# Attention with distance terms: the 96 contraction rows ordered by width first, by part second

## The edit

Row d of product g moves from partition 16 g + d to partition 6 d + g, in the tables, the queries, the keys and the row forms of q and k alike. The table in DRAM gets the same order, so that its window is still read as 96 rows. A load of one product writes 16 partitions that lie six apart. Sizes, counts, order and waits of the transfers stay as they were, and so do all matmuls.

```diff
@@ project
-   sp.dma_start(scratch["tables"][way, g * DH:(g + 1) * DH, :].rearrange("d (c j) -> (d c) j", j=WIDE),
+   sp.dma_start(scratch["tables"][way, :, g, :].rearrange("d (c j) -> d c j", j=WIDE),
                 wide_parts[way * P // 2:(way + 1) * P // 2, part, :]).then_inc(tables_out, 16)
@@ position
    def load_queries(qq, chunk):
        for g in range(GROUPS6):
-           sp.dma_start(queries[chunk][g * DH:(g + 1) * DH, :, :].rearrange("d (g h) s -> d g (h s)", h=HG),
+           sp.dma_start(queries[chunk][g::GROUPS6, :, :].rearrange("d (g h) s -> d g (h s)", h=HG),
    def load_keys(kt, half):
        for g in range(GROUPS6):
-           sp.dma_start(keys[g * DH:(g + 1) * DH, half].rearrange("d (g h) s -> d g (h s)", h=HG),
+           sp.dma_start(keys[g::GROUPS6, half].rearrange("d (g h) s -> d g (h s)", h=HG),
    def load_falling(qq, kt, h):
-       sp.dma_start(falling[h][:, :], scratch["tables"][0, :, bass.ds(start, WIN)]).then_inc(falling_in[h], 16)
+       sp.dma_start(falling[h][:, :], scratch["tables"][0, :, :, bass.ds(start, WIN)].rearrange("d g j -> (d g) j")).then_inc(falling_in[h], 16)
    def load_rising(qq, kt, h):
-       sp.dma_start(rising[h][:, :], scratch["tables"][1, :, bass.ds(start, WIN)]).then_inc(rising_in[h], 16)
+       sp.dma_start(rising[h][:, :], scratch["tables"][1, :, :, bass.ds(start, WIN)].rearrange("d g j -> (d g) j")).then_inc(rising_in[h], 16)
@@ attend
    def load_rows(h, slot, batch):
-           sp.dma_start(rows[slot][g * DH:(g + 1) * DH, :],
+           sp.dma_start(rows[slot][g::len(PART_A), :],
@@ build
-   "tables": nc.dram_tensor("tables", [2, ROWS, TABLE], BF16).ap(),
+   "tables": nc.dram_tensor("tables", [2, DH, len(PART_B), TABLE], BF16).ap(),
```

## The computation

```python
q, k, v = (heads(layernorm(x) @ W.T + b) for W, b in ((Wq, bq), (Wk, bk), (Wv, bv)))
scores = einsum('bqhd,bkhd->bhqk', q, k) / sqrt(16)
pos_emb = dist_emb[511 + pos_q - pos_k]               # positions are taken from a table of 1023 distances
scores = scores + einsum('bqhd,qkd->bhqk', q, pos_emb)
scores = scores + einsum('bkhd,qkd->bhqk', k, pos_emb)
x = x + einsum('bhqk,bkhd->bqhd', softmax(scores), v)
x = x + experts(layernorm(x))                          # top 2 of 16, and a shared one
```

## Baseline

| | us |
|---|---|
| time, median of 3 runs (lowest to highest) | 6159.56 (6133.51 to 6169.35) |
| time of the profiled execution | 6148.28 |
| span of the profiled execution | 6146.2 |
| PE busy | 5343.0 (87%) |
| DVE busy | 3683.4 (60%) |
| ACT busy | 3201.1 (52%) |
| packets of the queue of SyncE, share of 16 DMA engines | 79.6% |

### Its profile

How to read it: one execution, slowest core, us unless ns; L and a number is a source line. 1 busy time by engine, 2 the same in 40 slices (tenths; PEclk the granted TensorE clock), 3 DMA queues, 4 the chain that set the end, 5 groups by cost and what they waited for, 6 DMA issues and landing times. The chain is left out here.

```text
span 6146.2 us, 137529 instructions
## 1 busy us (share of the span) xinstructions
PE 5343.0 (87%) x48832; PEld 3999.2 (65%) x48832; DVE 3683.4 (60%) x5931; ACT 3201.1 (52%) x3856; POOL 112.9 (2%) x306
## 2 busy tenths in 40 slices
PE   6647777776777777899999999999998999999999
PEld 4447777776777777666666666666665555555555
DVE  4426566565565566788888888888887222222222
ACT  3335455454454555677777777777775111111111
POOL 0000000000000000000000000000000000000000
PEclk9868788777777788999999999999999999999999
DMA  8999999999999999999999999999998000000000
GB/s 202 226 230 301 302 327 327 296 324 297 293 325 304 303 326 312 268 266 265 273 268 273 262 274 266 267 269 272 266 269 227 7 14 14 14 7 14 14 14 7
DMA packets 1660814, 1349.52 MB, mean 220 GB/s; under 512 B 283248, under 2 KB 1500272, under 8 KB 1659744
## 3 DMA queue, kind: packets, MB, share of 16 engines
q1 hardware_dynamic: 1659616, 1340.56, 79.6%
q0 software_dynamic: 1152, 8.39, 0.4%
HBM read 743.63 MB, written 604.77 MB: 219 GB/s over the span
## 5 line engine op out<-in xcount | busy, mean ns | idle before, releaser
L528 DVE TENSOR_TENSOR z<-q_ps,units 128x1024 f32<-128x1024 f32 x1024 | 1246.2, 1224 | 931.3 <-PE q_ps L461 602.3
L503 ACT ACTIVATE units<-k_ps 128x1024 f32<-128x1024 f32 x1040 | 1093.3, 1058 | 1087.9 <-PE k_ps L470 729.2
L782 DVE CUSTOM_DVE_ANT_0 scores<-qk_ps,a_z 128x1024 f32<-128x1024 f32 x1024 | 1253.1, 1224 | 313.5 <-DMA a_z<-z_all 141.0
L470 PE MATMUL k_ps<-rising,keys 96*128 96x128 bf16 x8320 | 963.7, 272 | 418.6 <-DMA keys<-k_tiles_all 370.5
L741 ACT ACTIVATE probs<-scores,minus_max 128x1024 f32<-128x1024 f32 x1024 | 1173.1, 1146 | 78.4 <-DVE minus_max L782 77.5
L470 PEld LDWEIGHTS k_ps<-rising,keys 96*128 96x128 bf16 x8320 | 876.0, 193 | 428.6 <-issue 372.2
L681 PE MATMUL pt_ps<-a_ident,probs 128*128 128x128 f32 x8192 | 1105.5, 278 | 16.9 <-DVE probs_t L790 15.7
L461 PE MATMUL q_ps<-falling,queries 96*128 96x128 bf16 x8192 | 946.3, 270 | 169.4 <-DVE z L528 164.7
L681 PEld LDWEIGHTS pt_ps<-a_ident,probs 128*128 128x128 f32 x8192 | 897.2, 142 | 179.9 <-issue 130.5
L461 PEld LDWEIGHTS q_ps<-falling,queries 96*128 96x128 bf16 x8192 | 860.8, 194 | 182.8 <-DVE z L528 177.8
L1054 DVE TENSOR_TENSOR hidden<-second_ps,silu 128x512 f32<-128x512 f32 x320 | 221.3, 692 | 1013.2 <-ACT silu L1156 1013.2
(11 more groups left out here) (88 smaller groups left out, 2138.9 us busy)
## 6 DMA issues: line engine op xcount, KB each, us to landing
z_all<-z SPq DMA_DIRECT2D x1024, 512.0 KB, 9.1
a_z<-z_all SPq DMA_DIRECT2D x1024, 512.0 KB, 5.5
keys<-k_tiles_all SPq DMA_DIRECT2D x348, 256.0 KB, 13.2
queries<-q_tiles_all SPq DMA_DIRECT2D x96, 256.0 KB, 13.0
q_rows<-q_rows_all SPq DMA_DIRECT2D x768, 32.0 KB, 3.5
k_rows<-k_rows_all SPq DMA_DIRECT2D x768, 32.0 KB, 3.8
q_rows_all<-parts SPq DMA_DIRECT2D x48, 256.0 KB, 3.4
k_rows_all<-parts SPq DMA_DIRECT2D x48, 256.0 KB, 3.4
```

Source lines behind the costliest of these rows:

```text
L470: ins = nc.tensor.matmul(k_ps[step % 2][:, i // 4, (i % 4) * P:(i % 4 + 1) * P], keys[:, k // HK, :, k % HK], rising[h][:, P - 1 - k:2 * P ...
L503: nc.scalar.activation(to, k_ps[step % 2].rearrange("p a c -> p (a c)").rearrange("p (k r q) -> p r q k", q=QS, r=STEPS), ACT.Copy).then_i ...
L528: nc.vector.tensor_tensor(z[step % SLOTS].rearrange("p q (c k) -> p q c k", k=QS), q_ps[step % 2].rearrange("p a (q c k) -> p (a q) c k", ...
L782: nc.vector.tensor_tensor_reduce(out=scores[t % GT][:, :], in0=qk_ps[t % 2][:, :, :].rearrange("p a k -> p (a k)"), in1=z[t % ZSLOTS][:, : ...
```

## A guess before measuring

The prediction took the DMA engines to bound position: 6160 us, less 387 for faster key and query loads, plus 30 given back, gives about 5800 us. The range was 5690 to 5960 us, to hold 8 times in 10.

## Measured

Run time went down by 4.1%.

The changed kernel takes 5897.22 us (median of 4 runs, 5892.24 to 5899.85). The kernel before took 6147.9 us over the same measurements (median of 4 runs, one more than in the table of before). The ratio is 0.9587, with a 95% interval of 0.9564 to 0.9611: faster by 4.1%, about 251 us.

The account below looks back on a forecast made before the run.

Parts of the forecast that it names:

- the range given for loads of 200 to 320 GB/s: In position: key and query loads at 200 GB/s would save 238 us, at 320 GB/s 456 us.
- That DMA bounds `position`: In position, full DMA engines set the time: z stores 1269 us plus loads 820 us, 2089 of 2136 us.
- That the slow rate is a crowd at the written side: In position, key loads get 142 GB/s because they write 16 neighbouring partitions; stores from 128 partitions get 423.
- That the loads would run at 269 GB/s and take 433 us: In position, the 116 MB of key and query loads reach attend's rate for z loads, saving 387 us.
- 30 us had been set aside for waits on old keys: In position, 30 us given back: key halves still await reading of old contents, and 96 partitions are fewer than 128.
- That in `attend` TensorE is busy, so that the row loads change nothing there: In attend, TensorE is busy 1922 of 2000 us, so faster row loads bring nothing.
- That TensorE doesn't take over: In position, 16,512 matmuls need about 1,380 us at full clock, below the 1702 us of DMA.
- The rival named in the prediction: In position, 142 GB/s comes from short DRAM runs; time stays 6160 us; chance of within 0.5% was 0.08.

## Looking back

### Why the direction was right and two terms were off

**What decided the time.** Moving the rows of one product from 16 neighbouring partitions to 16 that lie six apart raised the rate of the key and query loads of `position` from about 142 to about 210 GB/s in the stretches shown (129 to 215 on the mean of the stage), while the mean share of the 16 DMA engines read 1.14, full, in both. The stage ended 294 us earlier. `attend` then gave back 46 us, since SyncE needs 0.53 in place of 0.37 us to issue a row load with a step. Together they are the 248 us between the traces. The forecast was 5800 us, a gain of 360; the gain was 109 less, 63 of it in `position` and 46 in `attend`. The time fell into the range given for loads of 200 to 320 GB/s, since 208 is inside it; the loss in `attend` was not foreseen.

**That DMA bounds `position`: right.** It was read from two kinds of stretch with full DMA engines, 423 GB/s in z stores and 142 in key loads; bytes over rates gave 2089 us for a stage of 2136. After the change the same sum is 537 MB at 419 and 116 MB at 210, 1282 + 552 = 1834 us, and the stage took 1847.

**That the slow rate is a crowd at the written side: right, but how widely the rows are spread isn't its measure.** The forecast had in mind how widely 16 rows are spread. What counts is how many of them fall to the fullest group of partitions, a group being four neighbours and the four that lie 32 further. Rows two apart on 32 partitions ran as fast as six apart on 96 (5829 and 5824 us with the row loads of `attend` put back), and three apart was slower than both (5913 us). In that kernel the transfers that place three rows in one group moved 135 to 150 GB/s, and those that place at most two moved 213 to 226, within the same load. The runs don't tell whether the crowd stands at the memory's way in or at the engines that write there, as the traces name no engine for a packet; that the place written decides is what they show. The Trainium skill, *SBUF — State Buffer*, section *Door 1: The DMA port swizzle*, has this map: four neighbouring partitions share a port, and adding 32 leads to the same port. The runs agree with the map: by groups of four alone, without the 32, three apart would put no more than two rows into a group, as two apart does, and yet it was slower. The page goes on to reckon the rate by the number of ports reached, 27.2 GB/s for each; 16 neighbours reach 4 of them, measured by its table at 104 GB/s for 1 MiB, and the trace showed 142 in a stretch of six such loads. Two apart, and three apart where three rows meet in a group, both reach eight ports, an estimate of 218 GB/s by that reckoning; the runs show 213 and about 140, and six apart, which reaches 13 or 14, moved 208. So here the number of ports reached didn't set the pace; the count in the fullest port went with it, and the measurement decides.

**That the loads would run at 269 GB/s and take 433 us: this step failed in size.** The rate was borrowed from `attend`, where a transfer covers all 128 partitions. A transfer of 16 rows six apart still puts two rows into one group, and got 208 GB/s, or about 552 us for the 116 MB: some 120 us more than forecast. Part of that was made up, since the sum had covered only 2089 of the 2136 us before and covers 1834 of the 1847 after, and 30 us had been set aside for waits on old keys; that these misses partly cancelled is luck. The stage gained 294 us where 357 were forecast.

**That in `attend` TensorE is busy, so that the row loads change nothing there: this step failed.** It weighed only the landing of those loads, not their issue. SyncE issues twelve row loads and eight z loads for each head in one order; where three row loads stand between two z loads, the z issues went from 2.51 to 2.83 us apart in the mean, and VectorE's wait for z from 128 to 215 us in 2000. With the row loads back on neighbours the whole kernel took 0.952 of the time before, in place of 0.9587, 41 us less; with them on neighbours but four idle semaphore raises before each, which moved no data, it was 64.5 us slower than without the raises. TensorE's busy share of 96% hid this: VectorE already waited 128 us for z in 2000 us of the kernel before, and the raises show that a later z lengthens the time.

**That TensorE doesn't take over: right on average, but closer than reckoned.** Its wait for keys fell from 371 to 124 us, and the stores of z still ran at 419 GB/s with full engines. In a stretch ahead of the loads the DMA share went down to 0.85 while 36 matmuls ran in 3 us, so for short times TensorE may set the pace. From 460 to 2100 us the DMA share was 1.04, so on average it doesn't; but TensorE was busy for 1420 of these 1640 us, at a mean granted clock of 0.82, where 1380 us at full clock had been reckoned for the whole stage.

The rival named in the prediction, that reading the parts from DRAM in short runs is what is slow, is excluded: the runs of 1 KB stayed as they were, and the loads became half as fast again.

### What to carry to other kernels

When a load onto few partitions moves far fewer bytes per second than a store beside it, with the DMA engines reading as full in both, count how many of its rows fall to the fullest group of partitions (four neighbours and the four that lie 32 further), and place the rows so that this number is small; wider spacing alone is no measure, as rows three apart were slower here than two apart. Price the issue of the new form too: where one engine hands out many small loads in order, 0.16 us more on each delays whatever is queued behind; here 28% of the delay came out as time of the kernel. Use the new placement where the bytes are (256 KB loads) and keep neighbours for the small ones (32 KB loads): with that mixture this kernel took 0.952 of the time before, in place of 0.9587.

### What the runs showed of the hardware that wasn't expected

- Issuing a transfer of 16 rows took SyncE at least 0.31 us with neighbouring partitions and at least 0.51 us (32 KB rows) or 0.58 us (256 KB key loads) with rows apart; two, three and six apart took the same 0.58 us for keys.
- The DMA engines read as full (mean share 1.14) at 142 GB/s and at 208: the crowd showed up as busy time of the engines, not as idle time, and only the GB/s beside the share gave it away.
- Of the delay added between z issues in `attend`, 28% came out as time of the kernel, at 163 us added as at 231; the tiles without row loads caught up the rest (their z issues moved from 1.83 to 1.60 us apart).
